# Neighbour picks masked in a column layout, with only each row's reach taken from the rows

## The diff under test

The host hands the adjacency over a second time, reordered so that a tile holds 128 columns (neighbours) on the partitions and a block's 512 rows along the free axis. These tiles are loaded straight into `picked`. For blocks 1 to 7 the row tiles still come in and VectorE scans them (`scan`), but only for the pads and for one number a row: ScalarE sums the signs of the counts (`sum_signs`), which tells up to which column the first sixteen edges reach. TensorE spreads pads (`turn_pads`) and reaches (`turn_reach`) over the partitions, ScalarE makes a byte mask of each group of four column tiles (`near_rows`), and VectorE ands it onto the tiles (`pick`). For block 0 TensorE counts the edges itself with triangular matmuls (`count_tile`) and ScalarE reads each count (`near_first`); no rows of block 0 are loaded. The turns of whole tiles and their copies (`turn_picks`, `store_picks`) and the start-up matmuls (`keep_clock`) are gone. The sums take 512 columns a matmul in place of 256 or 128. Nodes lie in blocks as (e p) in place of (p e), so the attention's mask tiles are read contiguously.

```diff
@@ -47,23 +47,12 @@
-ROWS = 5
-MOVES = 16
-TURNED_ON_PE = (0, 1, 2, 3)
...
@@ -88,10 +77,10 @@
-def two_layers(nc, x, adj, W1, b1, W2, b2, Wq, Wk, WvT, out):
-    x_v = x.rearrange("(b p e) d -> b p e d", b=NB, e=E)
-    out_v = out.rearrange("(b p e) d -> b p e d", b=NB, e=E)
-    adj_v = adj.rearrange("(b p e) j -> b p e j", b=NB, e=E)
+def two_layers(nc, x, adj, adj_cols, W1, b1, W2, b2, Wq, Wk, WvT, out):
+    x_v = x.rearrange("(b e p) d -> b p e d", b=NB, e=E)
+    out_v = out.rearrange("(b e p) d -> b p e d", b=NB, e=E)
+    adj_v = adj.rearrange("(b e p) j -> b p e j", b=NB, e=E)
...
@@ -242,56 +250,46 @@
+            def load_rows(k):
+                if k >= ROWS:
+                    sp.wait_ge(counted, k - ROWS + 1)
+                sp.dma_start(rows[:, k % ROWS, :], adj_v[1 + k // E, :, k % E, :]).then_inc(rows_loaded[k % ROWS], 16)
+            def load_cols(b, c):
+                sp.dma_start(picked[:, b % 2, c * E:(c + 1) * E, :], adj_cols[b, c]).then_inc(cols_loaded[b % 2][c], 16)
...
@@ -311,12 +309,14 @@
-            for m in range(1, NB * E):
-                b, q = m // E, m % E
-                if not on_pe(b, q):
-                    move_squares(b, q)
-                if m + E < NB * E:
-                    next_rows(b, q)
+            for b in range(1, NB):
+                if b < NB - 1:
+                    sp.wait_ge(agg_done, b)
+                    for c in range(NB):
+                        load_cols(b + 1, c)
+                for k in range(7 if b == 1 else 4 * b + 5, min(4 * b + 9, (NB - 1) * E)):
+                    load_rows(k)
+            sp.wait_ge(picks_ready, NB * NB)
...
@@ -374,61 +388,82 @@
+            def scan(k, n):
+                buf, before = past[k % 2], -float(PICK)
+                byte = rows[:, k % ROWS, :].rearrange("p (w t) -> p w t", t=2)
                 half = PAIRS // 2
                 if n == 0:
+                    dve.wait_ge(rows_loaded[k % ROWS], 16 * (k // ROWS + 1))
+                    if k >= 2:
+                        dve.wait_ge(summed, k - 1)
+                    order.mark(nc.vector.tensor_tensor_scan(buf[:, 0:half], byte[:, 0:half, 0], byte[:, 0:half, 1],
+                                                            before, ALU.add, ALU.add))
                 if n == 1:
                     order.wait()
+                    order.mark(nc.vector.tensor_tensor_scan(buf[:, half:], byte[:, half:, 0], byte[:, half:, 1],
+                                                            buf[:, half - 1:half], ALU.add, ALU.add))
                 if n == 2:
+                    if k == 0:
+                        dve.wait_ge(place_ready, 4)
+                    if k >= E:
+                        dve.wait_ge(pads_turned, k // E)
                     order.wait()
+                    total = buf[:, PAIRS - 1:PAIRS].unsqueeze(2).to_broadcast([P, PICK // 2, 2])
+                    order.mark(nc.vector.tensor_tensor(room, shifted_pairs[k % 2], total, ALU.subtract))
                     order.wait()
+                    nc.vector.tensor_tensor(pad[:, k % E, :], room.rearrange("p a c -> p (a c)"), place,
+                                            ALU.is_ge).then_inc(counted, 1)
+            def scan_all(k):
+                if k < (NB - 1) * E:
+                    for n in range(3):
+                        scan(k, n)
+            def pick(b, c):
+                g = b * NB + c
+                dve.wait_ge(near_ready, g + 1)
+                dve.wait_ge(cols_loaded[b % 2][c], 16 * (b // 2 + 1))
+                if b == 0 and c == NB - 1:
+                    dve.wait_ge(total_ready, 1)
+                elif b == 0:
+                    dve.wait_ge(tile_counted, (c + 1) * E + 2)
+                tiles = picked32[:, b % 2, c * E:(c + 1) * E, :]
+                nc.vector.tensor_tensor(tiles, tiles, near32[:, g % 2], ALU.bitwise_and).then_inc(picks_ready, 1)
...
+            def pad_rows(b):
+                dve.wait_ge(pads_turned, b)
+                dve.wait_ge(cols_loaded[b % 2][0], 16 * (b // 2 + 1))
+                tile = picked[0:PICK, b % 2, 0, :]
+                nc.vector.scalar_tensor_tensor(tile, far[0:PICK, 1, :], 1.0 / (PICK * PICK_BYTE), tile,
+                                               ALU.mult, ALU.max).then_inc(padded, 1)
+                dve.wait_ge(padded, b + 1)
...
@@ -531,35 +576,61 @@
...
+                    scan_all(9)
+                    pick(2, 2)
+                    pick(2, 3)
+                    continue
+                hid_low(b - 1)
+                q_low(b - 2)
+                v_low(b - 2)
+                pick(b, 4)
+                scan_all(4 * b + 2)
+                pick(b, 5)
+                pick(b, 6)
+                scan_all(4 * b + 3)
+                pick(b, 7)
+                scan_all(4 * b + 4)
                 add_residual(b - 1)
-                pieces(at_piece + 11, at_piece + 12)
+                if more:
+                    pad_rows(b + 1)
                 scale_h(b - 1)
-                if b == 1:
-                    weights_low()
-                pieces(at_piece + 12, at_piece + 16)
+                if more:
+                    pick(b + 1, 0)
+                    pick(b + 1, 1)
                 h_low(b - 1)
-                at_piece += 16
-                if b == 1:
-                    pieces(at_piece, at_piece + 2)
-                    at_piece += 2
+                scan_all(4 * b + 5)
+                if more:
+                    pick(b + 1, 2)
+                    pick(b + 1, 3)
             hid_low(NB - 1)
             q_low(NB - 2)
             v_low(NB - 2)
...
@@ -577,9 +648,8 @@
                     bank = (2 * g + u) % 4 if i is 0 else u
                     nc.vector.scalar_tensor_tensor(
-                        ring_tile[:, n % RING * 2 + u, :].rearrange("p (e i) -> p e i", e=E),
-                        no_edge[:, jb % NMASK, 2 * (r % 2) + u], NEG,
-                        sc[:, bank, :].rearrange("p (e i) -> p e i", e=E), ALU.mult, ALU.add).then_inc(copied, 1)
+                        ring_tile[:, n % RING * 2 + u, :], no_edge[:, jb % NMASK, 2 * (r % 2) + u], NEG,
+                        sc[:, bank, :], ALU.mult, ALU.add).then_inc(copied, 1)
...
@@ -708,16 +778,45 @@
-            def store_picks(b, q):
-                for h in range(2):
-                    act.wait_ge(tp_ready, 2 * pe_tiles(b, q) - 1 + h)
-                    if b >= 2:
-                        act.wait_ge(agg_done, b - 1)
-                    nc.scalar.copy(picked16[:, b % 2, 4 * q:4 * q + 4, 4 * h:4 * h + 4, :].rearrange("p a c i -> p c a i"),
-                                   tp16[:, h, :].rearrange("p (c a i) -> p c a i", c=4, a=4)).then_inc(stored[q], 1)
+            def near_first(c):
+                if c == 0:
+                    act.wait_ge(reach_ready, 1)
+                if c >= 2:
+                    act.wait_ge(picks_ready, c - 1)
+                for e in range(E):
+                    t = c * E + e
+                    act.wait_ge(tile_counted, t + 1)
+                    if t == 0:
+                        nc.scalar.copy(first_counts[0:PICK], far[0:PICK, 0, :])
+                    last = nc.scalar.activation(near[:, c % 2, e, :], far[:, t % 2, :], ACT.Relu, scale=-256.0,
+                                                bias=reach[:, 2 * NB:2 * NB + 1])
+                    last.then_inc(count_read, 1)
+                act.wait_ge(count_read, c * E + E)
+                act.sem_inc(near_ready, 1)
+            def near_rows(b, c):
+                g = b * NB + c
+                act.wait_ge(reach_turned, b)
+                act.wait_ge(picks_ready, g - 1)
+                nc.scalar.activation(near[:, g % 2, 0:2, :], far, ACT.Relu, scale=-256.0 / (PICK * PICK_BYTE),
+                                     bias=reach[:, 2 * c:2 * c + 1])
+                nc.scalar.activation(near[:, g % 2, 2:4, :], far, ACT.Relu, scale=-256.0 / (PICK * PICK_BYTE),
+                                     bias=reach[:, 2 * c + 1:2 * c + 2]).then_inc(near_ready, 1)
+            def sum_signs(k):
+                if k < (NB - 1) * E:
+                    act.wait_ge(counted, k + 1)
+                    if k >= E:
+                        act.wait_ge(reach_turned, k // E)
+                    with nc.allow_low_precision(reason="whole numbers within 2048"):
+                        nc.scalar.activation(past[k % 2], past[k % 2], ACT.Sign,
+                                             accum_out=spread[:, k % E:k % E + 1]).then_inc(summed, 1)
...
@@ -811,46 +907,93 @@
...
+                near_rows(b, 4)
+                near_rows(b, 5)
                 for c in range(HC):
                     relu(b - 1, c)
-                for q in (2, 3):
-                    if on_pe(b, q):
-                        store_picks(b, q)
-                if b == 1:
-                    weights_high()
-                    act.wait_ge(w_lo, 5)
-                if b < NB - 1 and on_pe(b + 1, 0):
-                    store_picks(b + 1, 0)
```

(273 more changed lines are left out.)

172 lines of the change are left out of this document (86 added, 86 removed).

## The computation

```python
h = jnp.maximum(_layernorm(x, axis=-1), 0.0)
# layer 0
_, idx = jax.lax.top_k(adj.astype(jnp.float32), 16)
hidden = h + jnp.sum(h[idx], axis=1) / 16
x = x + jax.nn.relu(hidden @ W1 + b1) @ W2 + b2
h = jnp.maximum(_layernorm(x, axis=-1), 0.0)
# layer 1
q, k, v = h @ Wq.T, h @ Wk.T, h @ Wv.T
scores = jnp.where(adj.T, q @ k.T, -1e30)
attn = jnp.where(adj.T, softmax(scores, axis=1), 0.0)
x = x + attn @ v
```

## The kernel as it stood

| | |
|---|---|
| median of three runs | 1172.7 us |
| the profiled execution's own time | 1172.59 us |
| its span in the trace | 1170.8 us |
| TensorE matmul busy | 1108.1 us (95%) |
| VectorE busy | 931.4 us (80%) |
| ScalarE busy | 560.2 us (48%) |
| GpSimd busy | 355.8 us (30%) |
| mean granted TensorE clock | 0.98 |

### Profiler output for the unedited kernel

One profiled execution on the slowest core, in us unless ns is written; L12 is line 12 of the kernel. 1 busy time (PEld: TensorE's weight loads), 2 busy tenths in 40 slices (PEclk: granted clock), 3 DMA queues, 4 the chain that ended last, 5 costly groups with the idle time before them and its releaser, 6 DMA issues.

```text
span 1170.8 us, 22388 instructions
## 1 busy us (share of the span) xinstructions
PE 1108.1 (95%) x8412; PEld 804.5 (69%) x8412; DVE 931.4 (80%) x1012; ACT 560.2 (48%) x586; POOL 355.8 (30%) x179
## 2 busy tenths in 40 slices
PE   4687899999999998989999999999999999999988
PEld 4585778878788784536666666666666666666677
DVE  6979596978869723799889889889879889889880
ACT  4723243443434324436554655655554555555474
POOL 0003020120201202005433443533443444444465
PEclk8798999999999999999999999999999999999999
DMA  9111212212222102221001201102102002001010
GB/s 334 40 55 36 71 57 90 73 61 77 80 74 90 38 23 69 72 65 33 20 27 37 68 22 47 61 18 65 43 27 72 27 27 72 27 27 63 0 37 18
DMA packets 48802, 65.61 MB, mean 56 GB/s; under 512 B 3056, under 2 KB 37232, under 8 KB 48752
## 3 DMA queue, kind: packets, MB, share of 16 engines
q1 hardware_dynamic: 10032, 34.22, 8.7%
q10 hardware_dynamic: 38720, 30.68, 8.2%
HBM read 52.30 MB, written 12.58 MB: 55 GB/s over the span
## 4 chain that ended last, share of the span: by engine, by line
issue 67%; POOL 21%; PE 5%; DVE 4%; ACT 1%; POOLq 1%; DMA 0%; ACTq 0%; DVEq 0%
POOL region L370 17%; POOL region L358 3%; POOL region L355 2%; PE ps L954 2%; PE ps L1147 1%; PE ps L1149 1%; PE ps L1148 1%; DVE region L430 1%; DVE region L437 1%; DVE region L393 1%; DVE region L389 1%; ACT v_lo L707 0%; ACT region L719 0%; DMA region<-in_adj 0%; ACTq L804 0%
## 5 line engine op out<-in xcount | busy, mean ns | idle before, releaser
L370 POOL TENSOR_TENSOR region<-region 128x1024 f16<-128x1024 f32 x128 | 291.9, 2281 | 403.9 <-ACT region L891 403.8
L1147 PE MATMUL ps<-v_hi,region 128*128 (+1 forms) x1024 | 279.7, 273 | 4.2 <-ACT region L903 4.2
L1149 PE MATMUL ps<-v_hi,region 128*128 (+1 forms) x1024 | 279.4, 273 | 0.0
L1148 PE MATMUL ps<-v_lo,region 128*128 (+1 forms) x1024 | 278.7, 272 | 0.0
L1132 PE MATMUL ps<-region,kT_hi 128*128 (+1 forms) x1024 | 265.2, 380 | 9.5 <-DVE region L579 5.1
L890 ACT ACTIVATE region<-region 128x1024 f16 (+1 forms) x128 | 135.2, 1056 | 290.2 <-DVE region L615 282.6
L954 PE MATMUL ps<-region 128*128 128x256 fp8e4 (+1 forms) x2336 | 241.4, 263 | 27.5 <-DVE region L430 24.0
L954 PEld LDWEIGHTS ps<-region 128*128 128x128 f16 x2336 | 208.3, 99 | 56.4 <-DVE region L430 25.5
L579 DVE SCALAR_TENSOR_TENSOR region<-region,ps 128x512 f32 (+2 forms) x256 | 168.2, 680 | 50.5 <-PE ps L1132 47.1
L593 DVE TENSOR_TENSOR region<-region 128x1024 f32<-128x1024 f32 x112 | 187.3, 1672 | 19.7 <-DVE region L579 15.1
L1132 PEld LDWEIGHTS ps<-region,kT_hi 128*128 (+1 forms) x1024 | 100.0, 98 | 113.6 <-issue 13.2
(11 more groups left out here) (91 smaller groups left out, 925.5 us busy)
## 6 DMA issues: line engine op xcount, KB each, us to landing
region<-in_adj SPq DMA_DIRECT2D x32, 512.0 KB, 3.9
region<-in_adj ACTq DMA_DIRECT2D x64, 256.0 KB, 3.1
x_scratch<-region ACTq DMA_DIRECT2D x8, 512.0 KB, 2.9
q_scratch<-region ACTq DMA_DIRECT2D x8, 512.0 KB, 2.7
region<-q_scratch SPq DMA_DIRECT2D x8, 512.0 KB, 4.6
region<-x_scratch SPq DMA_DIRECT2D x8, 512.0 KB, 4.3
out<-region SPq DMA_DIRECT2D x8, 512.0 KB, 2.6
region<-in_x ACTq DMA_DIRECT2D x7, 512.0 KB, 3.4
```

The costliest lines, as they stand in the source:

```text
L370: nc.gpsimd.tensor_tensor(p_lo[:, slot], p_f[:, slot % 2], p_hi[:, slot], ALU.subtract).then_inc(p_ready, 1)
L1147: nc.tensor.matmul(acc[:, e, 0:D + 1], hi, v_hi[:, tile, 0:D + 1], start=first, stop=False)
L1148: nc.tensor.matmul(acc[:, e, 0:D], hi, v_lo[:, tile, :], start=False, stop=False)
L1149: last = nc.tensor.matmul(acc[:, e, 0:D + 1], lo, v_hi[:, tile, 0:D + 1], start=False, stop=final)
```

## Forecast, written ahead of the run

TensorE was taken to set the pace in blocks 1 to 7. Losses of 30 us (blocks 2 to 5), 10 (blocks 0 and 1) and about 1 (block 6), less 4 (block 7), gave 37 us: 1210 us, range 1175 to 1238.

## Measured

The edit cost 7.4% of the run time.

The kernel became slower: 1259.76 us median of four runs (1258.57 to 1260.39) against 1172.4 us, a ratio of 1.0738 (95% interval 1.0701 to 1.0775). The profiled execution has a span of 1257.8 us, 87.0 us more than before.

A forecast was written before the change was run, and what follows sets the result against it.

The forecast's parts named there:

- Two chains reach TensorE, about 7 and 6 us a block: Waits for VectorE's low half of the hidden block at block end (5, up to 7 us) and the pad in mid-block (6).
- The change saves TensorE 4 us a block: Blocks 1 to 7: no fp32 turns (4.1 us), wider sums (1.1 us) less new turns (1.1 us): about 4 us saved.
- Blocks 2 to 5 lose about 12 us, save 4, net 7.5 each, 30 us: Middle blocks: both waits cost about 12 us a block against about 4 us of saved TensorE work, 30 us slower in all.
- An earlier end of block 0; blocks 0 and 1 together 10 us slower: First two blocks: block 0 ends earlier, then block 1 has longer waits; together 10 us slower.
- Block 6 about 1 us, block 7 gains 4: Last two blocks: block 6, without such scans, about 1 us slower; block 7 gains 4 us.
- The strongest other side, 1160 us: ScalarE and VectorE run ahead, only the 5 us chain is left, block 0 ends some 10 us sooner: 1160 us.

## Looking back

### Why the prediction was wrong

The direction was right, the size was not: forecast 1210 us, measured 1259.8. The main cause of the loss is that TensorE, which set the pace with no idle time, is made to wait twice in each block of the middle, for work that VectorE and ScalarE have queued behind other work; each wait also costs it clock afterwards. With the order of that work changed at both places, and nothing else, the kernel took 1200.8 us: 59.0 of the 87 us came back, while the two engines did the same work per block.

- *Two chains reach TensorE, about 7 and 6 us a block.* Right in place: 8.5 us at the block's end, where the low half of the hidden block comes behind the fourth AND, and 4.6 us in mid-block, where the pad comes behind the residual. That the sum fits (13 against 13.1 us) is luck, as the two errors cancel. At the block's end ScalarE's copies of the hidden block and of Q (1.8 us) also stand behind the sign sum, and one half of the scan took 4.26 in place of 2.35 us. Changing the order at the block's end alone gave 1215.3 us, in mid-block alone 1244.6 us.
- *The change saves TensorE 4 us a block.* Too much: its work at full clock went from 49.3 to 46.5 us, 2.8 us. The forecast took busy times, in which matmuls overlap: from start to start the fp32 turns were 3.5 us a block, not 4.1, and 128 wide sums take 27.6 us in place of 28.2 for 256 narrow ones, 0.6 us less and not 1.1.
- *Blocks 2 to 5 lose about 12 us, save 4, net 7.5 each, 30 us.* This is the term that failed; they lost 58.5 us, about 14.6 each. The forecast's own 7, 6 and 4 would have made 9. It counted the idle time and left out what TensorE does after it: the clock falls, and 32 sums take 7.9 to 9.8 us right behind these waits in place of 7.07. In one block of the middle, 64.0 us where it was 49.3: 13.1 us idle, 4.4 us of slower matmuls, 2.8 us saved, net 14.7 us. The low clock alone makes some 15 us in these four blocks: TensorE is busy for 49.7, 50.9, 50.9 and 49.8 us in them, against 46.5 at full clock.
- *An earlier end of block 0; blocks 0 and 1 together 10 us slower.* They lost 23.1 us, and the first half was wrong: block 0's sums ended 13.1 us later, not sooner. Block 0 no longer scans rows, but each of its 32 counts goes from TensorE to ScalarE (0.69 us a read, 22 us in all), and ScalarE does these reads in turn with the first normalisation. TensorE waits for them 8.1, 6.7, 5.4 and 5.1 us, and its clock falls. With TensorE kept busy in these waits the sums ended 9.0 us sooner and the kernel took 1250.5 us, 9.2 us less, so that much was clock. The other 4.1 us I put down to ScalarE's chain of reads and normalisation; that is argued from the trace, no run took it apart.
- *The same order at the ends of blocks 0 and 1,* which the forecast put into a lump. VectorE begins the low half of hidden block 0 6.4 us behind the end of the sums, in place of 1.1 before, since masks and ANDs of block 1 come first; TensorE waits 7.1 us. At the end of block 1 two scans and four ANDs of block 2 come first, and TensorE waits 16.2 us. No run changed the order there.
- *Block 6 about 1 us, block 7 gains 4.* They lost 5.3 and gained 1.9 us. Block 6 has no scan directly ahead of its chains, but its end still waits 5.1 us, and its first sums run at the low clock behind the wait of block 5 (9.75 us for 32). The attention, for which the forecast had no term, lost 2.0 us.
- *The strongest other side, 1160 us,* needed the engines to run far enough ahead that only a 5 us wait is left, and an earlier end of block 0. They didn't run ahead, because the orders of the three programs tie them to each other in every block.

The ends of the sums of block 0 before, then of blocks 0 and 1 after, each with the next block's first sums:

```profile
82.22 1.05 PE L965 MATMUL ps<-ident,region 128*128 128x128 f16 x16
85.80 3.79 PE L954 MATMUL ps<-region 128*128 128x128 fp8e4 x64 [1.64 <-DVE region L495]
```

```profile
95.29 1.07 PE L1139 MATMUL ps<-ident,region 128*128 128x128 f16 x16
...
104.17 8.35 PE L1129 MATMUL ps<-region 128*128 128x512 fp8e4 x32 [7.13 <-DVE region L540]
...
150.23 1.07 PE L1139 MATMUL ps<-ident,region 128*128 128x128 f16 x16
...
175.05 8.75 PE L1129 MATMUL ps<-region 128*128 128x512 fp8e4 x32 [16.16 <-DVE region L540]
```

Of the 50 us between forecast and measurement (37 against 87 us of loss), blocks 2 to 5 make 28.5, blocks 0 and 1 13.1, blocks 6 and 7 6.4 and the attention 2.0 us.

The clock first as the traces show it: in block 0, after 8.1 us without work, matmuls of 512 columns start 0.43 us apart, at the lower of the two levels, and after the work that follows 0.22 us apart; the granted clock from 20 to 40 us went from 0.67 to 1.00 when the waits were filled. The Trainium skill, page "TensorE: Matmul & The Clock Gate", section "HAM oscillation — how this bites in real kernels", says that a wait for data can return the array to the lower clock, so that each burst starts cold; the trace agrees, at 3.1 to 4.4 us in each of blocks 2 to 5. TensorE in block 0:

```profile
23.58 0.63 PE L1077 MATMUL ps<-region 128*128 128x512 fp8e4 x1
24.01 0.63 PE L1079 MATMUL ps<-region 128*128 128x512 fp8e4 x1
...
30.45 0.38 PE L1074 MATMUL ps<-region 128*128 128x512 fp8e4 x1
30.67 0.38 PE L1077 MATMUL ps<-region 128*128 128x512 fp8e4 x1
```

With both orders changed in blocks 2 to 6 the kernel is still 2.4% slower than before. Most of the 28 us that remain lie in the first two blocks: VectorE comes to the low half of hidden block 1 22.7 us later than before. And a block of the middle takes about 50.2 us against 49.3, since 3.7 us of idle TensorE eat the 2.8 us saved. So the order explains most of the loss, but changing it in these blocks doesn't make the change pay. Whether it pays with the order at the ends of blocks 0 and 1 changed as well is not shown.

### What to carry to other kernels

When work leaves the engine that sets the pace, write down for each of its waits what stands ahead of the awaited instruction in the other engines' programs; busy shares of 55% on both of them said nothing here, the order did. Waits of 4.6 and 8.5 us on TensorE cost about 1.3 times their length here (on average 13.2 us idle and 3.8 us of slower matmuls in blocks 2 to 5), while behind a wait of 1.3 us the sums ran at full clock. Put what the pacing engine waits for ahead of what is merely prepared for later, and take a steady block's length from a steady block, not from an average that holds the first and the last.

### What the runs showed of the hardware

The second half of a scan took 4.26 us in place of 2.35 us once in each of the blocks 2 to 5. In the same stretch GpSimd added a bias to a tile in SBUF:

```profile
287.70 2.89 POOL L369 TENSOR_TENSOR region<-region 128x1024 f32<-128x1024 f32 x1 [32.32 <-DMA region<-in_x]
```

GpSimd ends at 290.6 us, and 290.6 plus 2.35 is 292.9 us, where the scan that began at 288.5 ends (292.7). That fits a scan that stands still until GpSimd is done; it stood in the chain to the longer wait.

No run took the addition away, but two runs moved it. With the pad alone put earlier, the addition began 0.06 us before a first half of a scan and took 2.35 us; that scan took 4.43 us in place of 2.28. With both orders changed, the scan began 0.01 us before the addition and took its 2.28 us; the addition took 4.42 us. So whichever began first kept its length, and the other was longer by some 2 us.

```profile
279.94 2.35 POOL L369 TENSOR_TENSOR region<-region 128x1024 f32<-128x1024 f32 x1 [27.12 <-DMA region<-in_x]
280.00 4.43 DVE L407 TENSOR_TENSOR_SCAN region<-region 128x1024 bf16<-128x1024 uint8 x1
```

```profile
269.49 2.28 DVE L407 TENSOR_TENSOR_SCAN region<-region 128x1024 bf16<-128x1024 uint8 x1
269.50 4.42 POOL L369 TENSOR_TENSOR region<-region 128x1024 f32<-128x1024 f32 x1 [27.19 <-DMA region<-in_x]
```

The Trainium skill, page "SBUF — State Buffer", section "SBUF: two separate sides", says that VectorE and GpSimd share a pair of ports, and that an operation of VectorE with two inputs in SBUF and one of GpSimd that reads SBUF exclude each other on it for a whole instruction. These rows agree with it.
